# An autoencoder's last store: 117 rows in half-row pieces from GpSimd's queue and 11 rows from SyncE's, in place of one store from ScalarE's

## The chip, the cores and the metric

The kernel runs on one core of one Trainium2 chip. The metric is the device time of one execution in microseconds, as the median of several runs. Data comes from HBM and goes back to HBM through the core's 16 DMA engines, which all queues share.

## The reference

```python
def _L0_rec_ref(x, w, b):        # x (1024, 10202), w (10202, 32), b (32,), all float32
    h = jax.nn.sigmoid(x @ w + b)
    y_pred = jax.nn.sigmoid(h @ w.T)
    return y_pred                # (1024, 10202), float32
```

Both x and the output have 1024 rows of 10202 floats, 41.8 MB each.

## The kernel before, in words

The 1024 rows are eight tiles of 128 rows (`TILES`), one row on each SBUF partition. The columns are worked on in five chunks of 2048 (`CHUNKS`, `CHUNK`); the last one starts earlier, so that it ends with column 10202. TensorE turns x block by block (line 350) into PSUM, VectorE copies the turned blocks to SBUF (line 275), TensorE multiplies them with w and sums (line 357), ScalarE makes the hidden values (line 230), TensorE multiplies these with the columns of w (line 376), and ScalarE applies the sigmoid and writes `y_sb` (line 217), two activations for a chunk, each of which adds one to `probs_ready`.

Loads and stores are large. `MOVES = [0, 3]` cuts each tile in two moves: part 0 is columns 0 to 6143 (chunks 0 to 2), part 1 is columns 6144 to 10201 (chunks 3 and 4), 4058 columns. The first tile is loaded chunk by chunk and the second in three pieces; from then on SyncE issues two loads for a tile (line 139) as soon as the buffer of two tiles before is free. ScalarE issues the stores (line 197): the helper `store` waits until `probs_ready` has counted all activations of the part and issues one transfer of 128 rows. `y_sb` has two halves, so a tile's store must have landed before the tile two behind it is written; the semaphores `stored` count that.

The order on each engine is the order in which its block is written: a loop over pairs of tiles and a part written out behind it for the last tiles. The last tile, number 7, ends with five calls of `probs`; in the fifth, chunk 4, nothing but the last store follows. Part 0 of tile 7 is stored at 187.5 us and part 1 at 191.2 us. Both stand in ScalarE's own DMA queue, behind the stores of tile 6. SyncE then waits for the four `stored` semaphores (line 166), and this ends the kernel. GpSimd only builds constants: the identity, `same_d` and a zeroed place for the bias. It issues no DMA.

Of the kernel before, what the change touches and what calls it, by code (L numbers as in the profile page):

```python
# [5 lines left out]
def rec_autoencoder(nc: bass.Bass, x: bass.AP, w: bass.AP, b: bass.AP, y: bass.AP):  # L6
# [15 lines left out]
    ROWS, V = x.shape  # L22
    D = w.shape[1]
    P = 128
    G = P // D
    TILES = ROWS // P
# [10 lines left out]
    EVACS = 2  # L37
# [2 lines left out]
    MOVES = [0, 3]  # L40
    SECOND = [slice(0, 1), slice(1, 3), slice(3, 5)]
    W_FIRST = 2
    LATE = 2
    assert D == 32 and BLOCKS % (ROUND * CHUNK_ROUNDS) == 0 and TILES % 2 == 0 and TILES >= 4
    assert CHUNKS == 5
# [18 lines left out]
    with ctx:  # L64
        def sb(name, shape, dt=f32):
            return ctx.enter_context(nc.sbuf_tensor(name, shape, dt))
# [4 lines left out]
        def sem(name):  # L71
            return ctx.enter_context(nc.semaphore(name))
# [5 lines left out]
        turned = sb("turned", [P, TURNED, ROUND * P])  # L78
        quarters = sb("quarters", [P, P])
        h_sb = sb("h_sb", [P, 2, P])  # L80
        bias_rows = sb("bias_rows", [P, D])
        bias = sb("bias", [P, D])
        warm = sb("warm", [1, 1])
# [30 lines left out]
        h_ready = sem("h_ready")  # L114
        logits_ready = sem("logits_ready")
        probs_ready = sem("probs_ready")
        stored = [sem(f"stored{i}") for i in range(2 * len(MOVES))]

        w_part = w_sb[:, 0:CHUNKS - 1, :, :].rearrange("p c m d -> p c (m d)")
# [15 lines left out]
        @block.sync  # L135
        def _(sp):
            def load(t, parity, k):
                cols = move_cols(k)
                sp.dma_start(x_sb[:, parity, cols], x_tiles[t, :, cols]).then_inc(x_loaded[parity * len(MOVES) + k], 16)  # L139

            def load_first(c):
                cols = slice(c * CHUNK, min(V, (c + 1) * CHUNK))
                sp.dma_start(x_sb[:, 0, cols], x_tiles[0, :, cols]).then_inc(x_first[c], 16)  # L143

            def tile_step(t, parity):
                for k in range(len(MOVES)):
                    sp.wait_ge(round_turned, ROUNDS * t + move_stop(k) * CHUNK_ROUNDS)
                    load(t + 2, parity, k)

            load_first(0)  # L150
            load_first(1)
            sp.dma_start(w_part[:, 0:W_FIRST, :], w_rows[:, 0:W_FIRST, :]).then_inc(w_loaded, 16)  # L152
            load_first(2)
            sp.dma_start(w_part[:, W_FIRST:, :], w_rows[:, W_FIRST:, :]).then_inc(w_more_loaded, 16)  # L154
            sp.dma_start(w_sb[:, CHUNKS - 1, :, :].rearrange("p m d -> p (m d)"), w_end_rows  # L155
                         ).then_inc(w_end_loaded, 16)
            load_first(3)
            load_first(4)
            for k, chunks in enumerate(SECOND):
                cols = slice(chunks.start * CHUNK, min(V, chunks.stop * CHUNK))  # L160
                sp.dma_start(x_sb[:, 1, cols], x_tiles[1, :, cols]).then_inc(x_second[k], 16)  # L161
            with sp.Fori(0, (TILES - 2) // 2) as i:
                for e in range(2):
                    tile_step(2 * i + e, e)
            for each in stored:
                sp.wait_ge(each, 16 * TILES // 2)

        @block.gpsimd
        def _(pool):
            steps = [0]  # L170

            def step(ins):
                steps[0] += 1
                ins.then_inc(pool_step, 1)
                pool.wait_ge(pool_step, steps[0])

            step(nc.gpsimd.memset(ident[:, :], 0.0))
            nc.gpsimd.affine_select(out=ident[:, :], in_=ident[:, :], compare_op=ALU.not_equal, fill=1.0,  # L178
                                    base=0, pattern=[[-1, P]], channel_multiplier=1).then_inc(ident_ready, 1)
            nc.gpsimd.memset(bias_rows[:, :], 0.0).then_inc(bias_zeroed, 1)  # L180
            step(nc.gpsimd.memset(same_d[:, :], 0.0))
            for g in range(G):
                v = same_d[:, :].rearrange("p (g d) -> p g d", d=D)
                ins = nc.gpsimd.affine_select(out=v, in_=v, compare_op=ALU.not_equal, fill=1.0,  # L184
                                              base=-g * D, pattern=[[0, G], [-1, D]], channel_multiplier=1)
                if g < G - 1:
                    step(ins)
            ins.then_inc(consts_ready, 1)

        @block.scalar  # L190
        def _(act):
            def store(t, parity, c):

                for k in range(len(MOVES)):
                    if c + 1 == move_stop(k):
                        act.wait_ge(probs_ready, EVACS * (CHUNKS * t + c + 1))
                        act.dma_start(y_tiles[t, :, move_cols(k)], y_sb[:, parity, move_cols(k)]  # L197
                                      ).then_inc(stored[parity * len(MOVES) + k], 16)

            def copy_round(r):  # L200

                act.wait_ge(round_turned, r + 1)
                if r >= TURNED:
                    act.wait_ge(round_summed, r + 1 - TURNED)
                nc.scalar.copy(turned[:, r % TURNED, :], turn_ps[r % TURN_BANKS][:, :]).then_inc(round_copied_act, 1)  # L205

            def probs(t, parity, c, uses, logits=logit_ps):
                if uses is not None and c in MOVES:
                    act.wait_ge(stored[parity * len(MOVES) + MOVES.index(c)], 16 * uses)
                act.wait_ge(logits_ready, CHUNKS * t + c + 1)  # L210
                cols = y_sb[:, parity, chunk_cols(c)].rearrange("p (g v) -> p g v", v=BANK)
                per = G // EVACS

                for n, e in enumerate((1, 0) if c == CHUNKS - 1 else (0, 1)):
                    if n and c == CHUNKS - 1:
                        act.wait_ge(probs_ready, EVACS * (CHUNKS * t + c))
                    nc.scalar.activation(cols[:, e * per:(e + 1) * per, :],  # L217
                                         logits[:, e * per * BANK:(e + 1) * per * BANK].rearrange(
                                             "p (g v) -> p g v", v=BANK),
                                         ACT.Sigmoid).then_inc(probs_ready, 1)  # L220
                    if n == 0 and (uses is not None or c or parity):

                        if c:
                            store(t, parity, c - 1)
                        else:
                            store(t - 1, 1 - parity, CHUNKS - 1)

            def hidden(t, parity):
                act.wait_ge(sum_ready, t + 1)
                nc.scalar.activation(h_sb[:, parity, :], sum_ps[:, P:2 * P], ACT.Sigmoid,  # L230
                                     bias=bias[:, 0:1]).then_inc(h_ready, 1)

            def tile_step(t, parity, late_uses, uses):
                for c in range(CHUNKS):
                    if c == 1:
                        hidden(t - 1, 1 - parity)
                    if c < LATE:
                        probs(t - 2, parity, CHUNKS - LATE + c, late_uses)
                    else:
                        probs(t - 1, 1 - parity, c - LATE, uses)  # L240


            act.wait_ge(bias_zeroed, 1)
            act.dma_start(bias_rows[0:P:D, :], bass.AP(tensor=b.tensor, offset=b.offset, ap=[[0, G], [1, D]])
                          ).then_inc(bias_loaded, 16)
            act.wait_ge(ident_ready, 1)
            nc.scalar.activation(warm[0:1, 0:1], ident[0:1, 0:1], ACT.Sigmoid)  # L247
            for r in range(1, ROUNDS, 2):
                copy_round(r)
            act.wait_ge(bias_ready, 1)  # L250
            hidden(0, 0)
            for c in range(CHUNKS - LATE):
                probs(0, 0, c, None)
            tile_step(2, 0, None, None)
            tile_step(3, 1, None, 1)
            with act.Fori(0, (TILES - 4) // 2) as i:  # L256
                tile_step(2 * i + 4, 0, i + 1, i + 1)
                tile_step(2 * i + 5, 1, i + 1, i + 2)
            last = (TILES - 1) % 2
            hidden(TILES - 1, last)  # L260
            probs(TILES - 2, 1 - last, CHUNKS - 2, TILES // 2 - 1)
            probs(TILES - 2, 1 - last, CHUNKS - 1, TILES // 2 - 1, work_ps)
            for c in range(CHUNKS):
                probs(TILES - 1, last, c, TILES // 2 - 1, work_ps if c % 2 else logit_ps)
            store(TILES - 1, last, CHUNKS - 1)

        @block.vector
        def _(dve):
# [187 lines left out]
```

## Time and profile before

| what | us |
|---|---|
| median of three runs | 209.19 |
| the three runs | 209.14, 209.19, 210.77 |
| the profiled execution, whole | 210.42 |
| its span, from the first instruction to the last | 208.6 |
| DMA engines moving 85.06 MB, mean over the span | 408 GB/s |
| last store issued (span time) | 191.2 |
| SyncE's last wait passed (span time) | 208.2 |

All durations below are from the one profiled execution. Times within it count from the start of its span.

### The profile page before, as it was taken

To read this page: it belongs to the slowest core of one execution; us is meant where nothing else is said; L and a number is where in the kernel's file an instruction comes from. 1 tells how busy PE (TensorE), PEld (TensorE's weight loads), DVE (VectorE), ACT (ScalarE), POOL (GpSimd) and SP (SyncE) were. 2 spreads that over 40 slices of the span, in tenths; PEclk is the share of its full clock that TensorE was granted. 3 is DMA by queue.
4 is the path that set the end of the run, shared out by engine and by line. 5 is a ranking of instruction groups with operands and counts; after the bars stand their busy time and mean duration, and the time that the engine had idled before them with its cause. 6 is when DMAs were issued, how large, how long until landed. Compare 5 with 4: busy or idle time off the path is not lost.

```text
span 208.6 us, 5479 instructions
## 1 busy us (share of the span) xinstructions
PE 176.9 (85%) x2272; PEld 128.4 (62%) x2272; DVE 101.5 (49%) x166; ACT 87.2 (42%) x100; POOL 2.1 (1%) x12
## 2 busy tenths in 40 slices
PE   7887889999999999999999999999989997661000
PEld 6766777776777776777677776777756774210000
DVE  0466774666456754576546664566554562000000
ACT  2332201544355434554345533563336353896000
POOL 4000000000000000000000000000000000000000
PEclk9999999999999999999999999999999999999555
DMA  6999999999999999999999999999999998899991
GB/s 221 424 410 430 433 429 432 421 439 419 416 431 397 436 423 430 421 442 404 429 450 407 420 424 443 436 416 383 440 430 429 426 434 381 337 445 409 443 404 65
DMA packets 5892, 85.06 MB, mean 408 GB/s; under 512 B 632, under 2 KB 632, under 8 KB 1400
## 3 DMA queue, kind: packets, MB, share of 16 engines
q1 hardware_dynamic: 3568, 43.10, 49.5%
q10 hardware_dynamic: 2312, 41.79, 47.1%
q8 instruction: 9, 0.15, 0.3%
q14 instruction: 3, 0.02, 0.0%
HBM read 43.10 MB, written 41.79 MB: 407 GB/s over the span
## 4 chain that ended last, share of the span: by engine, by line
PE 55%; DMA 26%; ACT 6%; SPq 2%; issue 2%; ACTq 0%
PE work_ps L350 28%; DMA x_sb<-in_r_x_dram 26%; PE logit_ps L376 13%; PE work_ps L357 13%; ACT y_sb L217 6%; SPq L143 1%; PE work_ps L365 1%; SPq L155 0%; SPq L154 0%; SPq L161 0%; SPq L152 0%; ACT h_sb L230 0%; ACTq L197 0%; SPq L139 0%; ACTq L256 0%
## 5 line engine op out<-in xcount | busy, mean ns | idle before, releaser
L275 DVE COPY turned<-work_ps 128x512 f32<-128x512 f32 x150 | 93.9, 684 | 71.3 <-PE work_ps L350 71.2
L217 ACT ACTIVATE y_sb<-logit_ps 128x1024 f32<-128x1024 f32 x74 | 72.1, 1029 | 76.8 <-PE logit_ps L376 76.8
L350 PEld LDWEIGHTS work_ps<-ident,x_sb 128*128 128x128 f32 x640 | 78.1, 195 | 31.8 <-issue 22.0
L350 PE MATMUL work_ps<-ident,x_sb 128*128 128x128 f32 x640 | 89.6, 289 | 4.8 <-DMA x_sb<-in_r_x_dram 3.9
L376 PE MATMUL logit_ps<-w_cols,h_sb 32*128 32x512 f32 x296 | 42.2, 640 | 3.1 <-ACT y_sb L217 3.1
L357 PE MATMUL work_ps<-turned,w_sb 128*32 128x128 f32 x1280 | 43.2, 276 | 0.5 <-ACT h_sb L230 0.5
L357 PEld LDWEIGHTS work_ps<-turned,w_sb 128*32 128x32 f32 x1280 | 32.5, 109 | 9.9 <-ACT h_sb L230 5.3
L376 PEld LDWEIGHTS logit_ps<-w_cols,h_sb 32*128 32x128 f32 x296 | 11.6, 183 | 11.9 <-issue 6.8
L205 ACT COPY turned<-work_ps 128x512 f32<-128x512 f32 x10 | 5.9, 587 | 12.9 <-PE work_ps L350 12.9
L230 ACT ACTIVATE h_sb<-work_ps,bias 128x128 f32<-128x128 f32 x8 | 2.9, 367 | 11.6 <-PE work_ps L365 11.6
L217 ACT ACTIVATE y_sb<-work_ps 128x1024 f32<-128x1024 f32 x6 | 6.0, 1094 | 0.0
L376 PE MATMUL work_ps<-w_cols,h_sb 32*128 32x512 f32 x24 | 3.4, 639 | 1.8 <-ACT y_sb L217 1.3
L399 PE MATMUL work_ps<-ident 128*128 128x128 f32 x16 | 3.7, 421 | 1.5 <-POOL ident L178 1.5
L286 DVE STREAM_TRANSPOSE w_cols<-w_sb 128x512 f32<-128x512 f32 x5 | 4.9, 1036 | 0.0
L399 PEld LDWEIGHTS work_ps<-ident 128*128 128x128 f32 x16 | 3.3, 224 | 1.5 <-POOL ident L178 1.5
L281 DVE COPY quarters<-work_ps 128x128 f32<-128x128 f32 x8 | 2.3, 291 | 2.8 <-PE work_ps L357 2.1
L376 PEld LDWEIGHTS work_ps<-w_cols,h_sb 32*128 32x128 f32 x24 | 1.0, 183 | 3.7 <-ACT y_sb L217 2.9
L365 PE MATMUL work_ps<-quarters,same_d 128*128 128x128 f32 x16 | 3.2, 282 | 0.0
L365 PEld LDWEIGHTS work_ps<-quarters,same_d 128*128 128x128 f32 x16 | 2.4, 193 | 0.8 <-issue 0.8
L247 ACT ACT_TABLE_LOAD x1 | 1.3, 1283 | 2.7 <-issue 2.7
L184 POOL TENSOR_SCALAR_AFFINE_SELECT same_d<-same_d 128x128 f32<-128x128 f32 x4 | 1.2, 308 | 0.6
L309 DVE MEMSET w_sb<- 2x320 f32 x1 | 0.3, 325 | 0.1
(11 smaller groups left out, 1.8 us busy)
## 6 DMA issues: line engine op xcount, KB each, us to landing
out_dram<-y_sb ACTq DMA_DIRECT2D x8, 3072.0 KB, 21.1
x_sb<-in_r_x_dram SPq DMA_DIRECT2D x6, 3072.0 KB, 24.8
out_dram<-y_sb ACTq DMA_DIRECT2D x8, 2029.0 KB, 22.5
x_sb<-in_r_x_dram SPq DMA_DIRECT2D x7, 2029.0 KB, 25.9
x_sb<-in_r_x_dram SPq DMA_DIRECT2D x5, 1024.0 KB, 10.0
x_sb<-in_r_x_dram SPq DMA_DIRECT2D x1, 2048.0 KB, 21.9
w_sb<-in_L_rec_w_dram SPq DMA_DIRECT2D x2, 512.0 KB, 9.2
x_sb<-in_r_x_dram SPq DMA_DIRECT2D x1, 1005.0 KB, 15.6
```

The costliest lines, as they stand in the source:

```text
L143: sp.dma_start(x_sb[:, 0, cols], x_tiles[0, :, cols]).then_inc(x_first[c], 16)
L205: nc.scalar.copy(turned[:, r % TURNED, :], turn_ps[r % TURN_BANKS][:, :]).then_inc(round_copied_act, 1)
L217: nc.scalar.activation(cols[:, e * per:(e + 1) * per, :], logits[:, e * per * BANK:(e + 1) * per * BANK].rearrange("p (g v) -> p g v", v=B ...
L230: nc.scalar.activation(h_sb[:, parity, :], sum_ps[:, P:2 * P], ACT.Sigmoid, bias=bias[:, 0:1]).then_inc(h_ready, 1)
L275: nc.vector.tensor_copy(turned[:, slot, :], bank[:, :]).then_inc(round_copied, 1)
L281: nc.vector.tensor_copy(quarters[:, :], sum_ps[:, 0:P]).then_inc(quarters_copied, 1)
L286: nc.vector.transpose(w_cols[:, c, :].rearrange("k (i m) -> k m i", i=D), w_sb[:, c, :, :]).then_inc(w_cols_ready, 1)
L350: ins = nc.tensor.transpose(bank[:, j * P:(j + 1) * P], blocks[:, m, :], ident[:, :])
L357: ins = nc.tensor.matmul(sum_ps[j * D:(j + 1) * D, 0:P], w_sb[:, c, r % CHUNK_ROUNDS * ROUND + j, :], turned[:, (parity * ROUNDS + r) % TU ...
L365: nc.tensor.matmul(sum_ps[:, P:2 * P], same_d[:, :], quarters[:, :], start=True, stop=True).then_inc(sum_ready, 1)
L376: ins = nc.tensor.matmul(logits[:, g * BANK:(g + 1) * BANK], h_sb[at, parity, :], w_cols[at, c, :], start=True, stop=True)
L399: nc.tensor.transpose(turn_ps[0][:, 0:P], ident[:, :], ident[:, :])
```

## The change

The store of part 1 of tile 7, 128 rows of 4058 floats, leaves ScalarE's program. In its place GpSimd waits until `probs_ready` has its final count, 80, and stores rows 0 to 116, with a limit of 2029 floats (8116 bytes) on the length of one piece, so two pieces a row. SyncE waits for the same count and stores rows 117 to 127. GpSimd also issues two small transfers with `move_few`: 7 rows of 2x2 floats from x into a buffer `spare` that nothing reads, right behind its constants, and 12 such rows right behind its store. Four new semaphores count these transfers, and SyncE waits for them at the end; it waits for one store less on `stored[3]`.

```diff
@@ sync block, behind the loop @@
+            end = (TILES - 1) % 2 * len(MOVES) + len(MOVES) - 1
+            rest = slice(WIDE_ROWS, P)
+            sp.wait_ge(probs_ready, EVACS * CHUNKS * TILES)
+            sp.dma_start(y_tiles[TILES - 1, rest, move_cols(1)], y_sb[rest, (TILES - 1) % 2, move_cols(1)]
+                         ).then_inc(rest_stored, 16)
             for each in stored:
-                sp.wait_ge(each, 16 * TILES // 2)
+                sp.wait_ge(each, 16 * (TILES // 2 - (each is stored[end])))
+            sp.wait_ge(rest_stored, 16)
+            sp.wait_ge(wide_stored, 16)
+            sp.wait_ge(turn_to_seventh, 16)
+            sp.wait_ge(turn_to_first, 16)
@@ gpsimd block @@
+            def move_few(rows, col):
+
+                return nc.gpsimd.dma_start(spare[0:rows, col:col + 8].rearrange("p (a b) -> p a b", b=4)[:, :, 0:2],
+                                           x_tiles[0, 0:rows, 0:8].rearrange("p (a b) -> p a b", b=4)[:, :, 0:2])
...
             ins.then_inc(consts_ready, 1)
+
+
+            move_few(7, 0).then_inc(turn_to_seventh, 16)
+            pool.wait_ge(probs_ready, EVACS * CHUNKS * TILES)
+            wide = slice(0, WIDE_ROWS)
+            nc.gpsimd.dma_start(y_tiles[TILES - 1, wide, move_cols(1)], y_sb[wide, (TILES - 1) % 2, move_cols(1)],
+                                max_dma_last_dim=4 * HALF).then_inc(wide_stored, 16)
+            move_few(12, 8).then_inc(turn_to_first, 16)
@@ scalar block, its end @@
             for c in range(CHUNKS):
                 probs(TILES - 1, last, c, TILES // 2 - 1, work_ps if c % 2 else logit_ps)
-            store(TILES - 1, last, CHUNKS - 1)
```

`WIDE_ROWS` is 117 and `HALF` is 2029.

On GpSimd, the end of its program before, with the constants' last steps:

```order
L180 MEMSET bias_rows 128x32
L181 MEMSET same_d 128x128
L184 AFFINE_SELECT same_d<-same_d 128x128 [waits pool_step] x4
L64 UNCONDITIONAL_BRANCH
```

And the same place in the changed kernel:

```order
L203 MEMSET bias_rows 128x32
L204 MEMSET same_d 128x128
L207 AFFINE_SELECT same_d<-same_d 128x128 [waits pool_step] x4
L197 DMA spare<-in_r_x_dram 7x2x2
L217 DMA out_dram<-y_sb 117x2x2029 [waits probs_ready]
L197 DMA spare<-in_r_x_dram 12x2x2
L68 UNCONDITIONAL_BRANCH
```

Three transfers have come to GpSimd's queue; the middle one waits for the last probabilities.

On SyncE, the end of its program before (the last loads of the loop, and the closing waits):

```order
L147 REGISTER_ALU
L139 ISA [waits round_turned]
L139 DMA x_sb<-in_r_x_dram 128x4058
L162 REGISTER_ALU
L162 COMPARE_AND_BRANCH
L64 UNCONDITIONAL_BRANCH [waits stored2,stored3,stored1,stored0]
```

And in the changed kernel:

```order
L156 REGISTER_ALU
L148 ISA [waits round_turned]
L148 DMA x_sb<-in_r_x_dram 128x4058
L171 REGISTER_ALU
L171 COMPARE_AND_BRANCH
L177 DMA out_dram<-y_sb 11x4058 [waits probs_ready]
L68 UNCONDITIONAL_BRANCH [waits rest_stored,wide_stored,stored3,turn_to_seventh,stored2,turn_to_first,stored1,stored0]
```

The eleven rows stand between the last load and the closing waits. Nothing else moves but ScalarE's last store, which is gone.

## Rows read from the trace of the kernel before

**Rows 1.** The page, part 2: the span in 40 slices, and all DMA packets

```profile
DMA  6999999999999999999999999999999998899991
GB/s 221 424 410 430 433 429 432 421 439 419 416 431 397 436 423 430 421 442 404 429 450 407 420 424 443 436 416 383 440 430 429 426 434 381 337 445 409 443 404 65
DMA packets 5892, 85.06 MB, mean 408 GB/s; under 512 B 632, under 2 KB 632, under 8 KB 1400
```

**Rows 2.** Windows of the middle: length, busy time by engine, PEclk, DMA share, GB/s

```profile
60.00:100.00 40.00, 40.00 (x536) 28.71 (x528) 23.48 (x39) 18.25 (x20) 0.00 (x0) 1.00 1.00 424
100.00:140.00 40.00, 40.00 (x519) 28.98 (x516) 23.02 (x39) 19.89 (x22) 0.00 (x0) 1.00 1.01 428
```

**Rows 3.** Timeline of the last compute instructions and the last store's issue

```profile
187.53 0.34 ACTq L197 DMA_DIRECT2D out_dram<-y_sb  x1
...
187.55 1.14 PE L376 MATMUL logit_ps<-w_cols,h_sb 32*128 32x512 f32 x8 [0.69 <-ACT y_sb L217]
...
189.08 2.08 ACT L217 ACTIVATE y_sb<-logit_ps 128x1024 f32<-128x1024 f32 x2
191.19 0.34 ACTq L197 DMA_DIRECT2D out_dram<-y_sb  x1
```

**Rows 4.** Windows of the end, coarse and fine, columns as in rows 2

```profile
198.40:203.30 4.90, 0.00 (x0) 0.00 (x0) 0.00 (x0) 0.00 (x0) 0.00 (x0) 0.50 1.00 425
203.30:206.25 2.95, 0.00 (x0) 0.00 (x0) 0.00 (x0) 0.00 (x0) 0.00 (x0) 0.50 0.23 99
206.25:207.50 1.25, 0.00 (x0) 0.00 (x0) 0.00 (x0) 0.00 (x0) 0.00 (x0) 0.50 0.09 39
...
203.25:203.50 0.25, 0.00 (x0) 0.00 (x0) 0.00 (x0) 0.00 (x0) 0.00 (x0) 0.50 0.18 65
203.50:204.00 0.50, 0.00 (x0) 0.00 (x0) 0.00 (x0) 0.00 (x0) 0.00 (x0) 0.50 0.23 97
204.00:204.50 0.50, 0.00 (x0) 0.00 (x0) 0.00 (x0) 0.00 (x0) 0.00 (x0) 0.50 0.31 130
204.50:205.00 0.50, 0.00 (x0) 0.00 (x0) 0.00 (x0) 0.00 (x0) 0.00 (x0) 0.50 0.23 97
205.00:205.50 0.50, 0.00 (x0) 0.00 (x0) 0.00 (x0) 0.00 (x0) 0.00 (x0) 0.50 0.23 97
205.50:206.00 0.50, 0.00 (x0) 0.00 (x0) 0.00 (x0) 0.00 (x0) 0.00 (x0) 0.50 0.30 130
206.00:206.25 0.25, 0.00 (x0) 0.00 (x0) 0.00 (x0) 0.00 (x0) 0.00 (x0) 0.50 0.00 0
206.25:206.50 0.25, 0.00 (x0) 0.00 (x0) 0.00 (x0) 0.00 (x0) 0.00 (x0) 0.50 0.15 65
206.50:207.00 0.50, 0.00 (x0) 0.00 (x0) 0.00 (x0) 0.00 (x0) 0.00 (x0) 0.50 0.08 32
207.00:207.25 0.25, 0.00 (x0) 0.00 (x0) 0.00 (x0) 0.00 (x0) 0.00 (x0) 0.50 0.15 65
```

**Rows 5.** SyncE's closing waits that took time, line 166: durations, first and last start

```profile
L166 SPq EVENT_SEMAPHORE  x2: 17/22/28, 203.3 to 208.2; - x2
```

**Rows 6.** DMA of the first 15 us: the bias load, and all packets of its queue

```profile
q10 hardware_dynamic: 8, 0.00, 0.0%
...
bias_rows<-in_L_rec_b_dram ACTq DMA_DIRECT2D x1, 0.5 KB
```

**Rows 7.** Windows of the first loads, 8192 bytes a row, columns as in rows 2

```profile
5.00:7.50 2.50, 1.86 (x14) 1.60 (x14) 0.70 (x2) 0.46 (x1) 0.00 (x0) 1.00 0.99 414
7.50:10.00 2.50, 2.21 (x17) 1.95 (x18) 1.38 (x3) 1.17 (x3) 0.00 (x0) 1.00 1.06 432
```

**Rows 8.** ScalarE's sequencer at line 197: durations in ns, least, median, most

```profile
L197 ACTq DMA_DIRECT2D out_dram<-y_sb x16: 338/343/366, 48.7 to 191.2; - x16
L197 ACTq FUSED_REGOPS  x8: 37/37/37, 92.1 to 166.0; - x8
```

More of the change, by code:

```diff
@@ L42, in rec_autoencoder @@
     W_FIRST = 2
+    WIDE_ROWS = 117
+    HALF = (V - MOVES[1] * CHUNK) // 2
+    assert 2 * HALF == V - MOVES[1] * CHUNK
     LATE = 2
@@ L80, in rec_autoencoder @@
         h_sb = sb("h_sb", [P, 2, P])
+        spare = sb("spare", [P, 16])
         bias_rows = sb("bias_rows", [P, D])
@@ L116, in rec_autoencoder @@
         probs_ready = sem("probs_ready")
+        wide_stored = sem("wide_stored")
+        rest_stored = sem("rest_stored")
+        turn_to_seventh = sem("turn_to_seventh")
+        turn_to_first = sem("turn_to_first")
         stored = [sem(f"stored{i}") for i in range(2 * len(MOVES))]
```

## The prediction

> **What bounds the kernel now.** I read the page's slices first: from the second slice to the one before the last the DMA engines are nine tenths busy or more, at some 424 GB/s [rows 1], and all 85.06 MB pass in 5892 packets. The windows of the middle say the same with a share of 1.00 [rows 2]. PE is nearly full too, but its last matmuls end at 188.7 us, and ScalarE writes its last probabilities at 191.2 us [rows 3]; the span lasts to 208.6 us. So the last 17 us are stores alone. What is left to ask is whether the sixteen DMA engines end together, and they don't.
>
> The windows of the end [rows 4] show it. The last store is 128 rows of 4058 floats, 16.232 KB a row, 2.08 MB. It fills 198.4 to 203.3 us: 4.9 us at 425 GB/s, a share of 1.00. Behind it stands a tail of over 4 us at a share of 0.23, then 0.09. The fine windows count rows. One row starting in 0.25 us reads as 65 GB/s. From 203.5 to 206.0 the rates 97, 130, 97, 97, 130 are 3+4+3+3+4 = 17 rows. One engine takes a row in 16.232 KB / (425/16 GB/s) = 0.61 us, and 17 x 0.61 / 2.5 = 4.1, so **four of the sixteen engines are late**. After 206.0 three more rows start: one in 206.25 to 206.5, one in 206.5 to 207, one in 207.0 to 207.25. The late engines thus end at about 206.3, 206.3, 207.1 and 207.7 us, and the other twelve at 203.3 to 203.5. SyncE's waits agree: its last one is passed at 208.2 us [rows 5], half a microsecond behind the last row. The tail is 207.7 - 203.4 = 4.3 us in this execution; dealt evenly it would be 0.23 x 2.95 + 0.09 x 1.25 = 0.8 us.
>
> **How that stands to the median.** The profiled execution took 210.42 us: 208.6 of span and 1.8 around it. The median is 209.19 and the lowest 209.14, 1.2 us less. Either the surcharge of 1.2 us lies outside the tail, or the plain runs have a shorter one. The second would put the plain end at 206.4 us, which is where the two less late engines stop. I take it as likelier, since the two latest differ from that pair by just this much. The tail that a plain run can lose is then about 3 us, not 4.3.
>
> **What the change does to each engine.** The stores before the last are untouched, and so is the lag that the four late engines bring into it. Before, each engine has 8 rows of the last store. After, GpSimd's queue holds 117 = 13 x 9 rows and SyncE's 11 = 11 x 1. That a small transfer takes as many engines as it has rows has one witness here: the bias load of 4 rows makes 8 packets on its queue, 4 with data and 4 completions [rows 6]. The Trainium skill (DMA: Bandwidth & Descriptors, section "Why a DMA increments its semaphore by 16 and not by 1") says that the number of engines is the largest up to 16 that divides the slowest dimension, and that GpSimd's transfers start where the one before them left off; the trace agrees as far as those 8 packets go. Read from the code alone: seven rows, then 117 rows over thirteen engines, then twelve rows make 7+13+12 = 32, twice round, so that each execution begins at the same place; the thirteen engines are then 7 to 15 and 0 to 3. SyncE's eleven rows would go to the first eleven. That gives 10 rows on engines 0-3 and 7-10, 9 rows on 11-15, and 1 row on 4, 5 and 6.
>
> So in engine time: three engines lose 7 rows, 7 x 0.61 = 4.3 us each; eight gain 2 rows, 1.2 us; five gain 1 row, 0.6 us. If the three are late ones, they end at 207.7 - 4.3 = 203.4 at the latest. The engines on time end at 203.4 + 1.2 = 204.6.
>
> **The small costs.** (a) *ScalarE* loses one issue of 0.34 us [rows 3] with nothing behind it: nothing. (b) *SyncE* takes one store more, in front of its closing waits [rows 5]. Its loads are all done by then, and the eleven rows sit on an idle queue: nothing beyond the row already counted. The four new waits come after waits that last longer. (c) *GpSimd* is idle from 3.5 us; its first transfer of 14 pieces of 8 bytes goes out beside the first loads of the kernel and nobody waits for it before the end. (d) *Pieces.* Nine rows come as 18 pieces of 8116 bytes. The first loads of the kernel have rows of 8192 bytes and run at 414 and 432 GB/s [rows 7], against 425: between a gain of 2% and a loss of 3% on 5.5 us, so -0.1 to +0.2, I take 0. (e) *The twelve rows behind.* 24 pieces of 8 bytes stand behind the 9 rows of each engine in GpSimd's queue. They cost nothing where the engine is not last; where it is, the nearest price is the half microsecond between the last row and SyncE's passed wait. From 0 to 0.5, I take 0.2. (f) *GpSimd's issue.* ScalarE's issue takes 0.34 us; no row shows GpSimd issuing a transfer. The lower bound is that 0.34. It has a cover: ScalarE's queue still holds 3 MB of the first part of this tile and is full until 198.4 us, 7.2 us after the last probabilities. For a price well above that, take the 37 ns that ScalarE's sequencer needs for a register operation [rows 8] for each of the 234 pieces: 8.7 us, ready at 199.9. The engines take the pieces as they come and need until 203.9 for them anyway. So both bounds give 0.
>
> **The sum.** Tail on plain runs 3.0 us, replaced by two more rows, 1.2 us: -1.8; small costs +0.2. 209.19 - 1.8 + 0.2 = **207.6 us**, a gain of 0.8%. Against the profiled execution itself: end 207.7 becomes 204.6 + 0.2, so 210.42 - 2.9 = 207.5 us, if no late engine is left.
>
> **Rivals.**
> *1. A late engine is left (0.28).* Four are late and only three are spared. The fourth then has 9 or 10 rows on top of its lag: +0.6 or +1.2 us. For it speaks the plain count of rows 4. Against it: one of the late ones may be late only under the profiler, as the 1.2 us suggest. Were the fourth one of the pair that stops at 206.3, the plain end would be 206.4 + 0.6 or 1.2: 209.8 to 210.4 us. I put it at 209.8. This is also the rival on the slow side within the measurement's 1%.
> *2. The rows are dealt otherwise (0.12).* The same page and section says that GpSimd gives some direct copies all 16 engines with the rows divided by 16 and rounded up. In rows of this kernel: 117 in eights fills 14 engines, the fifteenth gets 5 and the last none, and SyncE's eleven go on top; late engines among the first eleven then have 9 rows, +0.6 us: 209.8. If the three spared engines are simply not the late ones, the late ones have 10 rows: 209.19 + 1.2 = 210.4.
> *3. GpSimd is too slow (0.13).* No row shows it, so this has a threshold. If its pieces start at S, behind 198.4, the end is S + 5.5. On plain runs this passes the old end of 206.4 from S = 200.9, 9.7 us after the last probabilities. As a rate: 234 pieces in 206.4 - 191.2 = 15.2 us are 65 ns a piece. At 80 ns the end is 191.2 + 18.7 = 209.9, and the time 209.19 + 3.5 = 212.7 us. Something fixed that a program pays for using GpSimd's queue at all, outside the span, belongs here too.
> *4. The whole tail goes (0.10).* If the profile's 1.2 us surcharge isn't in the tail, plain runs lose 4.3 - 1.2 - 0.2 = 2.9 us: 206.3 us.
> *5. Splitting is no use.* The Trainium skill (the same page, section "Rules for kernel authors") advises against two transfers to disjoint partition halves, since both use the same engines; by it the time would stay at 209.2. The trace bears this out for engines that are evenly loaded, and the windows from 203.5 us on show that they are not. By rows it means that the rows moved don't change who is last, which is rival 1 or 2 and has its chance there.
>
> **How the numbers follow.** Forecast 0.37, rivals 0.28, 0.12, 0.13 and 0.10. A measurement of this kernel tells about 1%, 2.1 us, from no change. Faster than 207.1: rival 4, and half of the forecast, whose two readings of the median lie on both sides: 0.29. Slower than 211.3: rival 3 and a little: 0.15. The range takes in the forecast, rivals 1, 2 and 4 down to 206.2 and up to 210.6, and leaves out rival 3.
>
> **What would show it.** The fine windows at the end: if right, a full share of DMA to about 203.5, then some thirteen engines' worth (0.8) to 204.0, eight (0.5) to 204.6, and nothing. If rival 1, one engine's row every 0.61 us (a share of 0.06) up to about 208. If rival 2, four of them still. If rival 3, a gap in the share between 198.4 and the start of GpSimd's rows. Page, part 3, should show the last store's bytes leave ScalarE's queue (41.79 to 39.71 MB), with 1.9 MB in a new one. What makes the forecast wrong first is the identity of the late engines, which no view names.

## The result and the profile after

The changed kernel takes 213.38 us, median of four runs (210.81 to 214.10); the kernel before, 209.55 beside it. The ratio is 1.0133, with a 95% interval of 1.0079 to 1.0187: **slower by 1.3%**, where 0.8% faster was forecast. Here and below, times are medians of all runs, while ratios leave out runs more than 1.5% above the fastest of their kernel (here the one of 214.10), so a ratio can differ from the quotient of two medians. The time lies above the whole range that was given. Six further runs gave 1.0119 (1.0066 to 1.0173) for the same kernel.

The profiled execution took 213.52 us, 211.7 of it span. Its page has these lines in place of [rows 1]: the slices in DMA share and GB/s, all packets, then the queues (packets, MB, share of 16 engines).

```profile
DMA  6999999999999999999999999999999994999983
GB/s 229 421 408 427 433 440 441 397 441 419 426 427 427 430 429 443 422 421 418 435 433 434 415 429 439 424 427 422 433 435 432 422 422 190 443 394 440 259 317 127
DMA packets 6138, 85.06 MB, mean 402 GB/s; under 512 B 761, under 2 KB 761, under 8 KB 1763
...
q10 hardware_dynamic: 2168, 39.71, 44.3%
q0 software_dynamic: 368, 1.90, 2.4%
```

ScalarE's queue fell to 39.71 MB and GpSimd's, q0, has 1.90, as the code says. The two low slices behind 440 (259 and 317) are new: in [rows 1] there stand 443 and 404.

One slice differs before the changed stores are issued: 190 GB/s, where [rows 1] has 381 and then 337. The loads are over there, and the DMA engines wait for ScalarE to issue the stores of tile 6. In windows of 172.5 to 180 us, the changed kernel first, then the kernel before, then the run pool128 (below):

```profile
172.50:180.00 7.50, 5.91 (x95) 3.57 (x97) 2.42 (x5) 3.57 (x6) 0.00 (x0) 1.00 0.60 251
172.50:180.00 7.50, 5.53 (x86) 2.56 (x78) 1.05 (x3) 3.96 (x5) 0.00 (x0) 1.00 0.85 358
172.50:180.00 7.50, 5.90 (x93) 3.56 (x96) 2.25 (x5) 3.56 (x5) 0.00 (x0) 0.97 0.59 246
```

A share of 0.60 in place of 0.85 is 1.9 us more in which the DMA engines move nothing. This **gap** goes with TensorE's granted clock early in the execution, shown here for the changed kernel in tenths:

```profile
PEclk9996999999999999999999999999999999996555
```

The 6 is a stretch of some 3 us at 0.50 (1.2 GHz) that begins near 18 us. TensorE had just waited for a load, from 15.3 to 18.1 us; in the run spread11 it waited from 15.9 to 18.0 us and its clock stayed at 1.00. The compute behind it runs late, up to the last probabilities. Of the sixteen profiles of this document six have such a stretch, and in them the share in 172.5 to 180 us is 0.57 to 0.63; in the other ten it is 0.84 to 0.94. Both profiles of the changed kernel are among the six, and so are moves_only and pool128, which are as fast as the kernel before. Pool128 has no small transfer ahead either, so the change isn't needed for the stretch. And the stretch and the gap are not what makes the changed kernel slow by themselves, but profiles with and without them must be compared with care.

The issues are cheap, nearer to the prediction's lower bound than to its price well above. The timeline of the end (start, us, engine, line), for [rows 3]:

```profile
190.46 2.07 ACT L248 ACTIVATE y_sb<-logit_ps 128x1024 f32<-128x1024 f32 x2
192.56 0.40 SPq L177 DMA_DIRECT2D out_dram<-y_sb  x1
192.84 0.77 POOL L217 DMA_DIRECT2D out_dram<-y_sb  x1 [188.33 <-ACT y_sb L248]
193.61 0.57 POOL L197 DMA_DIRECT2D spare<-in_r_x_dram  x1
```

GpSimd needs 0.77 us for its 234 pieces, 3.3 ns a piece. The last probabilities are 1.3 us later than before. That goes with the stretch at half clock: they end at 190.3 to 191.2 us in the ten profiles without it and at 192.3 to 194.3 us in the six with it.

That end, in windows with the columns of [rows 2], is where to look against [rows 4]:

```profile
194.00:196.00 2.00, 0.00 (x0) 0.00 (x0) 0.00 (x0) 0.00 (x0) 0.18 (x1) 0.50 0.98 393
196.00:198.00 2.00, 0.00 (x0) 0.00 (x0) 0.00 (x0) 0.00 (x0) 0.00 (x0) 0.50 1.66 347
198.00:200.00 2.00, 0.00 (x0) 0.00 (x0) 0.00 (x0) 0.00 (x0) 0.00 (x0) 0.50 0.46 160
200.00:202.00 2.00, 0.00 (x0) 0.00 (x0) 0.00 (x0) 0.00 (x0) 0.00 (x0) 0.50 0.95 364
202.00:206.00 4.00, 0.00 (x0) 0.00 (x0) 0.00 (x0) 0.00 (x0) 0.00 (x0) 0.50 0.81 293
206.00:208.00 2.00, 0.00 (x0) 0.00 (x0) 0.00 (x0) 0.00 (x0) 0.00 (x0) 0.50 0.72 268
208.00:210.00 2.00, 0.00 (x0) 0.00 (x0) 0.00 (x0) 0.00 (x0) 0.00 (x0) 0.50 0.29 118
```

Two more things are to be seen. First a **dent**: a share of 1.66 and right behind it 0.46. A packet's whole time is counted where it starts, so this is packets that started in 196 to 198 us and took far longer than they should. Bytes tell the loss: 347 and 160 GB/s over four microseconds are 1.01 MB where 425 GB/s would be 1.70, 1.6 us of the whole machine. The mean share over the four is 1.06: all sixteen engines are occupied, and yet little moves. Then, from 202 us on, a share of 0.8, thirteen engines of sixteen, but at 293 GB/s where thirteen engines should give 345.

Who the slow packets belong to is shown by the queues of 190 to 212 us (packets, MB, share of 16 engines over 22 us):

```profile
q10 hardware_dynamic: 227, 4.23, 48.1%
q0 software_dynamic: 336, 1.90, 23.4%
q1 hardware_dynamic: 22, 0.18, 8.8%
```

SyncE's eleven rows (q1: 11 with data, 11 completions) hold 8.8% of 16 x 22 us, 31.0 us of engine time, **2.8 us a row where 0.61 was reckoned**. GpSimd's pieces hold 82.4 us, 0.352 a piece where 0.305 is their share of a row.

### The profile page after: what moved, and what is told of

Same layout as the page of the kernel before. It is cut to its first block, busy times and chain, and to the rows that moved or that the text cites. A ratio compares the mean times of both kernels' runs of the same rounds, so it can differ in the third digit from the quotient of the medians.

```text
span 211.7 us, 5484 instructions
## 1 busy us (share of the span) xinstructions
PE 178.5 (84%) x2272; PEld 130.4 (62%) x2272; DVE 101.3 (48%) x166; ACT 87.2 (41%) x100; POOL 4.2 (2%) x15
## 3 DMA queue, kind: packets, MB, share of 16 engines
q10 hardware_dynamic: 2168, 39.71, 44.3%
## 4 chain that ended last, share of the span: by engine, by line
PE 74%; DMA 7%; ACT 6%; issue 2%; SPq 1%; DVE 1%; ACTq 1%; POOL 0%; POOLq 0%; DVEq 0%
PE work_ps L380 38%; PE logit_ps L406 17%; PE work_ps L387 17%; DMA x_sb<-in_r_x_dram 7%; ACT y_sb L248 5%; PE work_ps L395 1%; SPq L152 1%; DVE w_cols L316 0%; ACTq L68 0%; POOL out_dram L217 0%; DVE turned L305 0%; POOLq L68 0%; SPq L164 0%; SPq L163 0%; SPq L161 0%
## 5 line engine op out<-in xcount | busy, mean ns | idle before, releaser
L380 PEld LDWEIGHTS work_ps<-ident,x_sb 128*128 128x128 f32 x640 | 80.3, 196 | 31.0 <-issue 21.5
L380 PE MATMUL work_ps<-ident,x_sb 128*128 128x128 f32 x640 | 91.5, 293 | 4.5 <-DMA x_sb<-in_r_x_dram 3.8
L236 ACT COPY turned<-work_ps 128x512 f32<-128x512 f32 x10 | 5.9, 587 | 15.3 <-PE work_ps L380 15.3
L217 POOL DMA_DIRECT2D out_dram<-y_sb x1 | 0.8, 771 | 188.3 <-ACT y_sb L248 188.3
L197 POOL DMA_DIRECT2D spare<-in_r_x_dram x2 | 1.3, 626 | 0.3 <-issue 0.3
```

Source lines behind the costliest of these rows:

```text
L380: ins = nc.tensor.transpose(bank[:, j * P:(j + 1) * P], blocks[:, m, :], ident[:, :])
```

## The experiments

Ratios are to the kernel before, run beside each on the same chip. Engine time a row is the queue's share of 16 x 22 us by the count of rows or pieces, always from the same view.

**before_again**: no edit.

> The kernel before, unchanged, for a second profile. Fixed-late theory (four engines are always the late ones, by 3 to 4 us): a full DMA share to about 203.4 us of the span or the like, then rows at about 4 engines' pace for 3 us, then one or two more rows; span near 208.6. Rival, chance theory (which engines are late, and by how much, differs from execution to execution): a tail of another shape, with one or two engines' pace, or a shorter one; the span may then be 206 to 208.

210.06 us, one run, span 208.3. The end in windows:

```profile
200.00:202.00 2.00, 0.00 (x0) 0.00 (x0) 0.00 (x0) 0.00 (x0) 0.00 (x0) 0.50 1.06 455
202.00:203.00 1.00, 0.00 (x0) 0.00 (x0) 0.00 (x0) 0.00 (x0) 0.00 (x0) 0.50 0.12 49
203.00:205.00 2.00, 0.00 (x0) 0.00 (x0) 0.00 (x0) 0.00 (x0) 0.00 (x0) 0.50 0.10 41
205.00:207.00 2.00, 0.00 (x0) 0.00 (x0) 0.00 (x0) 0.00 (x0) 0.00 (x0) 0.50 0.06 24
```

A share of 0.12 and 0.10 is two engines, not four, and 0.06 is one, until 207. So here *one* engine is late, by 4.8 us (from about 202.5 to 207.3), where in [rows 4] the latest was 4.3 us late and three others were late with it. Those three need not be: the four of the prediction were an accident of one execution.

**spread11**: SyncE reads other partitions, everything else stays.

```diff
-y_sb[rest, (TILES - 1) % 2, move_cols(1)]
+y_sb[0:121:12, (TILES - 1) % 2, move_cols(1)]
```

> The changed kernel, but SyncE's eleven rows read SBUF partitions 0, 12, ... 120 in place of 117 to 127 (so these eleven half rows of the output hold other rows' data). Same queues, same engines, same bytes. Neighbour theory (eleven engines fetching from neighbouring partitions at once wait for each other, and hold up what stands behind them): SyncE's rows take 0.6 to 1.2 us each in place of 2.8, the dent in the DMA rate at 198 to 200 us is gone, and the time falls by about 1.7 us against the changed kernel, to about 211 to 211.7 if that is 213. Rival, start of GpSimd's queue (its pieces coming in hold everything up): SyncE's rows stay at 2.5 to 3 us, the dent stays, time unchanged.

209.96 us, ratio 1.0022 (0.9984 to 1.0061). The same queues, bytes and destinations, only other source partitions, and 1.0 to 1.1% comes back. The queues of 190 to 212 us and the windows of the end:

```profile
q10 hardware_dynamic: 189, 3.62, 40.7%
q0 software_dynamic: 336, 1.90, 22.8%
q1 hardware_dynamic: 22, 0.18, 2.9%
```

```profile
194.00:196.00 2.00, 0.00 (x0) 0.00 (x0) 0.00 (x0) 0.00 (x0) 0.00 (x0) 0.50 1.05 430
196.00:198.00 2.00, 0.00 (x0) 0.00 (x0) 0.00 (x0) 0.00 (x0) 0.00 (x0) 0.50 0.84 265
198.00:200.00 2.00, 0.00 (x0) 0.00 (x0) 0.00 (x0) 0.00 (x0) 0.00 (x0) 0.50 0.95 355
200.00:202.00 2.00, 0.00 (x0) 0.00 (x0) 0.00 (x0) 0.00 (x0) 0.00 (x0) 0.50 0.78 285
202.00:204.00 2.00, 0.00 (x0) 0.00 (x0) 0.00 (x0) 0.00 (x0) 0.00 (x0) 0.50 0.84 325
204.00:206.00 2.00, 0.00 (x0) 0.00 (x0) 0.00 (x0) 0.00 (x0) 0.00 (x0) 0.50 0.62 256
206.00:208.00 2.00, 0.00 (x0) 0.00 (x0) 0.00 (x0) 0.00 (x0) 0.00 (x0) 0.50 0.02 8
```

A row of SyncE now takes 2.9% of 352 us / 11 = 0.93 us. The window of 160 GB/s is gone; a shallower one of 265 remains. This rules out the destination in HBM and the start of GpSimd's queue as the cause of the slow rows. This profile has no stretch at half clock (a share of 0.84 in 172.5 to 180 us), so its span doesn't compare with the changed kernel's; the pair act117 and act117_spread below, both without the stretch, shows the same fall of SyncE's rows.

**left_out**: the store of SyncE and its wait are deleted.

```diff
-            sp.dma_start(y_tiles[TILES - 1, rest, move_cols(1)], y_sb[rest, (TILES - 1) % 2, move_cols(1)]
-                         ).then_inc(rest_stored, 16)
...
-            sp.wait_ge(rest_stored, 16)
```

> The changed kernel without SyncE's store: the second part of rows 1013 to 1023 of the output isn't written. It moves 0.18 MB less. Neighbour theory: the dent goes and eight engines have a row less: 1.7 + 0.6 us less than the changed kernel. If the eleven rows cost only their bytes: 0.4 to 0.6 us less. Rival, start of GpSimd's queue: the dent stays.

209.98 us, 1.0036 (1.0002 to 1.0069), a share of 0.98 and 393 GB/s in 196 to 198 and again, 0.97, in 198 to 200 us: no dent. But it doesn't beat spread11 although it has a row less on eleven engines. Even with nothing of SyncE's left, and 0.18 MB of the output not written, no gain over the kernel before remains.

**act117**: no GpSimd transfer; ScalarE stores the 117 rows, SyncE the eleven.

```diff
-            store(TILES - 1, last, CHUNKS - 1)
+            wide = slice(0, WIDE_ROWS)
+            act.wait_ge(probs_ready, EVACS * CHUNKS * TILES)
+            act.dma_start(y_tiles[TILES - 1, wide, move_cols(1)], y_sb[wide, (TILES - 1) % 2, move_cols(1)]
+                          ).then_inc(wide_stored, 16)
```

> No GpSimd transfers: the 117 rows go from ScalarE's queue, whole rows, thirteen engines from the first on, and SyncE stores the eleven rows 117 to 127. Neighbour theory: SyncE's rows again take 2.5 to 4 us each and the DMA rate has its dent, some 1.5 us; the time is 1.5 to 3 us above the kernel before. If GpSimd's queue is the cause: SyncE's rows take 0.6 to 1.2 us, no dent, and the time is the kernel before's plus 0.6 to 1.2 us for two more rows on eleven engines, if those on the first thirteen are the late ones, or less.

214.62 us, 1.0214 (1.0155 to 1.0274), with SyncE's rows at 8.4% of 352 us / 11 = 2.7 us:

```profile
q10 hardware_dynamic: 326, 5.61, 65.3%
q1 hardware_dynamic: 22, 0.18, 8.4%
```

The slow rows need no GpSimd transfer.

**after_again**: the changed kernel, no edit.

> The changed kernel, unchanged, for more runs beside the others of this call and a second profile. Neighbour theory: SyncE's eleven rows again take 2.5 to 3 us each of engine time, a dent in the DMA rate where they run, 212 to 213.5 us. If that dent was an accident of one execution: rows of 0.6 to 1 us and 210 us.

212.57 us, 1.0119 (1.0066 to 1.0173), with SyncE's queue at the same 8.8%: the dent is no accident.

**two_apart**: a dose between the two.

```diff
-y_sb[rest, (TILES - 1) % 2, move_cols(1)]
+y_sb[100:121:2, (TILES - 1) % 2, move_cols(1)]
```

> The changed kernel, with SyncE's eleven rows read from every second partition, 100, 102, ... 120 (so these half rows of the output hold other rows' data). Neighbour theory with a dose: if groups of four neighbouring partitions share one way out, 117 to 127 are three groups with 3, 4 and 4 rows, and 100 to 120 by twos are six groups with two each or one; SyncE's rows take about half of the changed kernel's, 1.2 to 1.6 us, and the time lies between spread11's 210.0 and the changed kernel's, 210.5 to 211.5. Rival, only directly neighbouring partitions disturb each other: as spread11, 0.9 us a row and 210.0 us.

211.66 us, 1.0062 (1.0025 to 1.0099). The ratio lies between the two, though its interval overlaps both of theirs; the queue's price is clearer:

```profile
q1 hardware_dynamic: 22, 0.18, 3.8%
```

1.2 us a row. So a row takes 2.8, 1.2 and 0.93 us as the partitions go from neighbours to twos to twelves apart, and the ratios go 1.0119, 1.0062, 1.0022. The Trainium skill (SBUF — State Buffer, section "Door 1: The DMA port swizzle") maps partitions to sixteen DMA ports, eight to a port: four neighbours, and the four that lie 32 further on. By its table partitions 117 to 127 lie on three ports with 3, 4 and 4 rows, 100 to 120 by twos on six with two or one, and 0 to 120 by twelves on eleven. The traces agree in the order and about in the size: four rows that share one port would take 4 x 0.61 = 2.4 us, and 2.8 was measured; two would take 1.2, and 1.2 was; one alone 0.61, and 0.93 was.

**pool128**: the whole last store from GpSimd's queue, nothing for SyncE.

```diff
-            store(TILES - 1, last, CHUNKS - 1)
...
+            pool.wait_ge(probs_ready, EVACS * CHUNKS * TILES)
+            nc.gpsimd.dma_start(y_tiles[TILES - 1, :, move_cols(1)], y_sb[:, (TILES - 1) % 2, move_cols(1)]
+                                ).then_inc(wide_stored, 16)
```

> The kernel before with its last store, all 128 rows and whole, issued from GpSimd's queue in place of ScalarE's; no pieces, no small transfers, no share for SyncE. It prices the queue by itself. If GpSimd's queue is cheap (its issue is covered): 209.2 to 209.8 us, as before. Rival, the queue costs by itself (descriptors, or rows dealt to the engines otherwise than in ScalarE's stores): 210.5 to 212.

209.86 us, 1.0005 (0.9976 to 1.0034). Its queue:

```profile
q0 software_dynamic: 144, 2.08, 22.2%
```

78.1 us of engine time for 128 rows, 0.61 a row: the price of ScalarE's. GpSimd's queue has no cost clear of the noise. This profile has the gap (0.59), and its tail is short: 479 GB/s in 203 to 204 us, 65 and 32 in the two microseconds behind, the last row at about 206.4.

**spread_start0**: spread11, with no rows ahead and three behind, so that the spared three are others.

```diff
-            move_few(7, 0).then_inc(turn_to_seventh, 16)
...
-            move_few(12, 8).then_inc(turn_to_first, 16)
+            move_few(3, 8).then_inc(turn_to_first, 16)
```

> spread11 without the seven rows ahead and with three rows behind in place of twelve, so that by the reading of the code the thirteen engines are the first thirteen and the spared ones the last three (SyncE's rows still read partitions 0, 12, ... 120). Theory that the change spares the right engines (the one late in every profile is among the three it spares): the late one now has 10 rows on top of its lag of 3 to 5 us: 210.5 to 212 us, and the profile ends with one engine's rows for some 3 us. Rival, who is late changes from execution to execution and sparing is worth nothing: as spread11, 210.0 us, without such an end.

211.18 us, 1.0080 (1.0051 to 1.0110). The end:

```profile
204.00:205.00 1.00, 0.00 (x0) 0.00 (x0) 0.00 (x0) 0.00 (x0) 0.00 (x0) 0.50 0.65 244
205.00:206.00 1.00, 0.00 (x0) 0.00 (x0) 0.00 (x0) 0.00 (x0) 0.00 (x0) 0.50 0.35 130
206.00:207.00 1.00, 0.00 (x0) 0.00 (x0) 0.00 (x0) 0.00 (x0) 0.00 (x0) 0.50 0.14 57
207.00:208.50 1.50, 0.00 (x0) 0.00 (x0) 0.00 (x0) 0.00 (x0) 0.00 (x0) 0.50 0.04 16
```

The end is drawn out down to one engine (0.14, then 0.04), where spread11 stops with 0.62 and 0.02; neither profile has the stretch at half clock. Against spread11 the intervals just overlap (up to 1.0061, from 1.0051 on), and the medians are 1.2 us apart. So sparing the three engines that the change spares is probably worth about half a per cent against sparing three others. Which engines these are is read from the code; the views name none.

**spare56** and **spare45**: 126 rows on fourteen engines, two rows for SyncE.

```diff
-    WIDE_ROWS = 117
+    WIDE_ROWS = 126
...
-            move_few(12, 8).then_inc(turn_to_first, 16)
+            move_few(11, 8).then_inc(turn_to_first, 16)
```

(spare45 has 6 rows ahead and 12 behind instead.)

> A candidate for a version that beats both: 126 rows on fourteen engines with 9 rows each from GpSimd (seven rows ahead, eleven behind), so that by the reading of the code engines 5 and 6 are spared; SyncE stores two rows, 126 and 127. If the engine that is late in every profile is 5 or 6: its lag is hidden, the others have one row more than before (0.6 us) and the two neighbouring rows cost little; 208.5 to 209.5 us. If it is engine 4: it has 9 rows on top of its lag, 210 to 210.5 us.

> As spare56, but with six rows ahead and twelve behind, so that engines 4 and 5 are spared. If the late one is 4 or 5: 208.5 to 209.5 us; if it is 6: 210 to 210.5. Both candidates alike and near 209 would make it engine 5.

210.70 us, 1.0074 (1.0044 to 1.0103), and 211.26 us, 1.0071 (1.0044 to 1.0097). Neither beats the kernel before, both lie above all that was expected of them, and being alike they don't tell which engine is the late one. SyncE's two rows, 126 and 127, take 1.0% and 1.4% of 352 us, 1.8 and 2.5 us each: even two neighbours are dear while GpSimd's and ScalarE's rows go on beside them. That is more than the 1.2 us of two_apart, which also has two rows to a port, so counting SyncE's rows on a port doesn't give the whole price.

**whole_rows**: spread11 without the limit on a piece.

```diff
-                                max_dma_last_dim=4 * HALF).then_inc(wide_stored, 16)
+                                ).then_inc(wide_stored, 16)
```

> spread11 without the limit on a piece: GpSimd's 117 rows go whole. If the half-row pieces only cost or save nothing: 210.0 us, and 117 data packets on GpSimd's queue. Rival, rows dealt to the engines otherwise for want of the split (eights on fourteen engines and five on the next): the engines that are late keep their 8 rows and SyncE's one comes on top, 210 to 210.8 us, and the DMA share at the end is that of fifteen engines, 0.9, and then of the late one.

214.14 us, 1.0216 (1.0191 to 1.0241), far outside both expectations. Its queues:

```profile
q0 software_dynamic: 176, 1.90, 27.5%
q1 hardware_dynamic: 22, 0.18, 2.7%
```

117 rows take 96.8 us of engine time, **0.83 us each** in place of 0.61 (two pieces of spread11 take 0.69), and SyncE's are cheap. So the limit on the pieces does more than cut rows. The likely reason is the deal of the prediction's second rival: eight rows on fourteen engines, five on one and none on the last. The Trainium skill (DMA: Bandwidth & Descriptors, section "Why a DMA increments its semaphore by 16 and not by 1") states it for some of GpSimd's direct copies. The trace names no engine, so this deal isn't shown here; for half-row pieces the share of 0.81 shows thirteen engines instead. By the port table of the Trainium skill (SBUF — State Buffer, section "Door 1: The DMA port swizzle"), blocks of eight rows always put two engines on one port (rows 0 and 32, 8 and 40, and so on), blocks of nine never do while the engines keep step. That whole rows are the dearer ones, 0.83 against 0.69, fits this in direction; two rows sharing a port throughout would be 2 x 0.61 = 1.22. Nor do the rows' own prices explain the time: (96.8 - 80.3) / 16 = 1.0 us, of the 4.2 between whole_rows and spread11.

**moves_only**: the kernel before plus the two small transfers.

> The kernel before with the two small transfers of GpSimd alone (7 rows ahead, 12 rows behind the last probabilities), the last store whole on ScalarE's queue. Expected: as before, 209.4 to 209.9 us, since both run beside the stores. Rival, using GpSimd's queue has a price of its own at the kernel's start or end: 210.5 or more.

```diff
+            move_few(7, 0).then_inc(turn_to_seventh, 16)
+            pool.wait_ge(probs_ready, EVACS * CHUNKS * TILES)
+            move_few(12, 8).then_inc(turn_to_first, 16)
```

209.54 us, 1.0005 (0.9990 to 1.0019): free. Its profile, of an execution that took just this median, is also the best measure of the tail when the gap is there, since all else is the kernel before:

```profile
203.00:204.00 1.00, 0.00 (x0) 0.00 (x0) 0.00 (x0) 0.00 (x0) 0.00 (x0) 0.50 1.21 519
204.00:205.00 1.00, 0.00 (x0) 0.00 (x0) 0.00 (x0) 0.00 (x0) 0.00 (x0) 0.50 0.09 33
205.00:206.00 1.00, 0.00 (x0) 0.00 (x0) 0.00 (x0) 0.00 (x0) 0.00 (x0) 0.50 0.04 16
206.00:207.00 1.00, 0.00 (x0) 0.00 (x0) 0.00 (x0) 0.00 (x0) 0.00 (x0) 0.50 0.04 16
```

Fifteen engines end at about 204.6 us and one goes on alone to 206.7: a tail of 2.1 us, not 4.3. In the kernel before, where the share in 172.5 to 180 us was 0.85 and 0.94, the tail was 4.3 and 4.8 us. The gap delays the engines that were on time, and the late one catches up in it, so the end of the kernel hardly moves (206.7 here, 207.7 and 207.3 there).

**act117_spread**: act117 with SyncE reading partitions 0, 12, ... 120 (the edit of spread11).

> act117, but SyncE's eleven rows read partitions 0, 12, ... 120 (so these half rows of the output hold other rows' data). No GpSimd transfer in it. Neighbour theory: SyncE's rows take about 0.9 us each in place of 2.7 and the time falls by about 2.3 us, to 212.3. Rival, in act117 it is the deal of ScalarE's 117 rows that costs: SyncE's rows fall too, or not, but the time stays within 0.7 us of 214.6.

212.98 us, 1.0182 (1.0127 to 1.0237). Its queue:

```profile
q1 hardware_dynamic: 22, 0.18, 2.6%
```

SyncE's rows fall from 2.7 to 0.83 us without any GpSimd transfer, as in spread11. The time falls by 1.6 us in the medians, but the intervals overlap, so as a time this is inconclusive. And it stays 1.8% above the kernel before though SyncE's rows are cheap, so in these two something else costs as well, which no run prices.

**pool128_pieces**: pool128 with the limit of half a row.

```diff
-                                ).then_inc(wide_stored, 16)
+                                max_dma_last_dim=4 * HALF).then_inc(wide_stored, 16)
```

> pool128 with each row in two pieces of 8116 bytes. If half rows are free: 209.9 us as pool128, and 256 pieces that take 0.305 us each. Rival, a piece has a price (10% more engine time, as the pieces of the changed kernel show, 0.35 us each): 210.3 to 210.5 us.

209.54 us, 0.9999 (0.9982 to 1.0016). 22.6% of 352 us by 256 pieces is 0.311 us a piece:

```profile
q0 software_dynamic: 272, 2.08, 22.6%
```

Half rows are free too. So the 0.34 to 0.35 us in the changed kernel and spread11 are not a price of pieces as such; what is left as their cause is the new deal of the rows.

## Why the prediction was wrong, step by step

*The failed step* is (b) of the small costs: SyncE's eleven rows were put at "nothing beyond the row already counted". The queue was idle, but the engines and the partitions weren't. These are eleven neighbouring partitions that are read at once, and a row took 2.8 us in place of 0.61. The engines are occupied meanwhile (a share of 1.06 at 254 GB/s in 196 to 200 us), with ScalarE's and GpSimd's rows queued behind. 31.0 - 11 x 0.61 = 24.3 us of engine time is 1.5 us over sixteen engines, and undoing just this (spread11) takes the ratio from 1.0119 to 1.0022, 2.0 us. The stretch at half clock doesn't explain this away: the single times fall in two groups, 210.8 to 211.7 and 213.2 to 213.9 us for the changed kernel, 209.4 to 210.3 and 211.5 to 212.1 for spread11, with the profiled executions of the first in its upper group and that of the second in its lower one, and between like groups there are still some 1.8 us. No rival held it: the second had other deals of the rows, the third a slow GpSimd.

*The sum without it* was off as well. It gave 0.9924 of the median, and spread11 is at 1.0022, 2.0 us more. Two terms of it were mis-sized. The first is (d), and with it the statement that the stores before the last are untouched. Pieces are free alone (pool128_pieces, 0.311 us) and cost 0.343 in spread11, 18 x 0.032 = 0.6 us on each engine that has them. ScalarE's rows slow down beside them: 3.62 MB at 425/16 GB/s are 136 us of engine time, and 40.7% of 352 are 143. Added up over the queues, spread11 loses 3.5 (SyncE), 8.9 (GpSimd) and 7 us (ScalarE) of engine time against undisturbed rows, 1.2 us over sixteen engines; the changed kernel loses 24.3, 11 and 10, which is 2.8 us. The second is the gain, 3.0 us of tail on plain runs. It rested on four late engines of one profile. The profile of moves_only, at the median time, has one late engine and 2.1 us; that of pool128, at 209.11 us, 1.8. So of the 2.0 us that spread11 misses, 1.2 are lost engine time, and the other 0.8 about fit the smaller tail, as an estimate. spread_start0 against spread11 says 1.2 us for sparing, and that only against the choice of three others.

*The end redone.* Moves_only and the changed kernel both have the gap, so their profiles can be set side by side. Fifteen engines end at 204.6 us in the first. An engine with ten rows adds two rows (1.2), one slow row of SyncE (2.2), the surcharge of 18 pieces (18 x 0.041 = 0.7) and its share of ScalarE's slower rows (0.6): 209.3 us. The windows of the changed kernel fall off from 208 us on, and its last pieces start behind 210 us. What those last engines met in addition isn't shown.

*What the prediction read wrongly.* The slices of [rows 1] aren't nine tenths busy throughout: two at 172 to 183 us are 8, with 381 and 337 GB/s. That is the gap, and with it the engines' lags at the end differ from one execution to another. The kernel before bears a longer gap, because its late engine catches up in it; by this reading a kernel that has given more rows to its engines on time bears it less.

*What held.* The reading of the bound: DMA nearly from start to end, sixteen engines that don't end together. The deal of the change: the windows show thirteen engines' share (0.81) after 202 us. That the right engines were spared, perhaps, by spread_start0. That GpSimd's issue (0.77 us), its queue (pool128), the small transfers (moves_only), and ScalarE's lost issue cost nothing. Rivals 1, 2 and 3 did not decide: the time lies 3.0 us above the higher one of the first two, and GpSimd was not slow. The Trainium skill (DMA: Bandwidth & Descriptors, section "Rules for kernel authors") advises against two transfers to disjoint partition halves, and the prediction set that aside. By it the time would be 209.2 us where 213.4 was measured; the measurement decides, and the split is worse than useless here.

*What stays open.* Which engine the late one is, and why; why TensorE's clock falls near 18 us in some executions (none of the four profiles without a GpSimd transfer has it, six of the twelve with one do, which is too few to tell); and what costs in act117_spread and whole_rows beyond their rows. No version that was run beats the kernel before; pool128, pool128_pieces and moves_only equal it.

## What to carry to other kernels

Before rows of a transfer are moved to another queue, ask from which partitions the engines will read at the same moment: a handful of neighbouring partitions spread over as many engines can be several times dearer (2.8 us a row here) than the same rows within a full 128-row transfer (0.61). An even finish of the DMA engines is worth at most the tail less its own work (4.3 - 0.8 us here), and a tail should be seen in several profiles before rows are dealt by it: here it was 4.3, 4.8, 2.1 and 1.8 us. Where a transfer's rows must go to fewer engines, test the deal by its queue's engine time a row: 0.61 us is an undisturbed row of this kernel, and anything above it asks for a reason. When a profile is compared with another, look first whether they are alike up to the place of the change.

## What the runs showed of the hardware that was not expected

Eleven half-tile rows of 16.2 KB from partitions 117 to 127 took 2.8 us each on eleven engines, 1.2 us from every second partition, 0.93 us from every twelfth. The same 117 rows from GpSimd's queue took 0.83 us whole, and 0.69 us as two pieces, probably because the limit on the piece's length changed which engine gets which row; with all 128 rows the pieces made no difference (0.61 and 0.62 us). GpSimd issued 234 pieces in 0.77 us. One DMA engine was 4.3 and 4.8 us behind the rest at the end in the two profiles of the kernel before, and 1.8 to 2.1 us where the engines had all waited some 3 us for the last tiles' compute. And a stretch of some 3 us at half clock near 18 us (twice as long in left_out) went, in all six profiles that have it, with that longer wait at 172 to 180 us.
